# A 256-column fill by GpSimd behind each row gather of the graph layers

**Profiler page.** One profiled execution on the slowest core, in us unless ns is written; L12 is line 12 of the kernel. 1 busy time (PEld: TensorE's weight loads), 2 busy tenths in 40 slices (PEclk: granted clock), 3 DMA queues, 4 the chain that ended last, 5 costly groups with the idle time before them and its releaser, 6 DMA issues. The chain is left out here.

```text
span 5127.8 us, 76949 instructions
## 1 busy us (share of the span) xinstructions
PE 3348.7 (65%) x13714; PEld 2373.2 (46%) x13715; DVE 2396.8 (47%) x5338; ACT 1265.0 (25%) x5289; POOL 2284.4 (45%) x2343
## 2 busy tenths in 40 slices
PE   4602766667777677798745454545455547999998
PEld 3401433334444444466623333333333335898887
DVE  4502666666666666685334444444444436111111
ACT  2201333333333333342300000000000034333333
POOL 5162454555555555200455555555555540333332
PEclk9856788888888888898877777777777757999999
DMA  8442232233333333200133333333333343666665
GB/s 200 135 126 57 71 80 75 77 78 81 83 81 79 82 77 80 50 0 4 62 84 83 81 85 84 85 83 85 82 85 87 83 122 107 173 172 170 167 173 136
DMA packets 292154, 487.95 MB, mean 95 GB/s; under 512 B 145282, under 2 KB 193360, under 8 KB 291592
## 3 DMA queue, kind: packets, MB, share of 16 engines
q0 software_dynamic: 127312, 325.41, 25.9%
q1 hardware_dynamic: 155903, 158.55, 10.6%
q10 hardware_dynamic: 8880, 3.34, 0.3%
HBM read 430.09 MB, written 57.50 MB: 95 GB/s over the span
## 5 line engine op out<-in xcount | busy, mean ns | idle before, releaser
L880 POOL DMA_INDIRECT g_rows<-rows,g_recs x1856 | 1755.7, 946 | 1564.2 <-DVE g_msg L1031 896.1
L918 PE MATMUL g_pA<-g_msg,k_ident 128*128 128x264 f32 x3712 | 1100.5, 448 | 154.4 <-DVE g_msg L1031 92.9
L918 PEld LDWEIGHTS g_pA<-g_msg,k_ident 128*128 128x128 f32 x3712 | 793.6, 225 | 500.3 <-issue 360.1
L920 PE MATMUL g_pA<-g_accs,k_ident 128*128 128x264 f32 x928 | 369.4, 486 | 843.4 <-DVE g_accs L1038 529.9
L909 PE MATMUL g_pE<-g_ew,g_recT 128*128 128x512 f32 x936 | 581.6, 754 | 281.3 <-ACT g_recT L949 201.8
L1031 DVE TENSOR_TENSOR g_msg<-g_rows,g_pp 128x1024 f32 (+1 forms) x464 | 564.8, 1217 | 312.3 <-ACT g_pp L974 244.7
L920 PEld LDWEIGHTS g_pA<-g_accs,k_ident 128*128 128x128 f32 x928 | 189.3, 226 | 953.6 <-DVE g_accs L1038 583.5
L969 ACT ACTIVATE g_msg<-g_dd (+1 forms) x464 | 113.5, 245 | 1793.2 <-DVE g_dd L1077 1206.5
L909 PEld LDWEIGHTS g_pE<-g_ew,g_recT 128*128 128x128 f32 x936 | 197.6, 229 | 515.6 <-issue 479.2
L1977 PE MATMUL e_pY<-e_w,e_hT 128*128 x1632 | 374.9, 383 | 23.0 <-issue 22.4
L1966 PEld LDWEIGHTS e_pH<-e_xT,e_w 128*128 128x128 f32 x3264 | 382.5, 193 | 5.2
(11 more groups left out here) (415 smaller groups left out, 3596.0 us busy)
## 6 DMA issues: line engine op xcount, KB each, us to landing
e_w<-in_L_ffn_W SPq DMA_DIRECT2D x110, 1024.0 KB
g_rows<-rows,g_recs POOLq DMA_INDIRECT x1856
g_recs<-slots SPq DMA_DIRECT2D x468, 8.0 KB
tok<-e_xall SPq DMA_DIRECT2D x7, 910.0 KB
rows<-p_row SPq DMA_DIRECT2D x50, 119.0 KB
own<-p_row SPq DMA_DIRECT2D x50, 119.0 KB
p_x<-in_x SPq DMA_DIRECT2D x1, 5600.0 KB
own<-p_x SPq DMA_DIRECT2D x1, 5600.0 KB
```

The lines of the kernel that those rows point to most:

```text
L880: pool.indirect_dma_start(out=rows[:, r, j, :], out_offset=None, in_=rows_d, in_offset=bass.IndirectOffsetOnAxis(ap=recs[:, r, 4 * j:4 * j ...
L918: t_.matmul(pA[:, b, 0:MW], K["ident"][:], msg[:, b, j, :], start=(j == 0), stop=False)
L920: t_.matmul(pA[:, b, 0:MW], K["ident"][:], accs[:], start=False, stop=True).then_inc(agg_ok, 1)
```

**Timings so far.**

| | us |
|---|---|
| median of 3 runs | 5135.62 (5128.25 to 5138.52) |
| the profiled execution | 5129.34 |
| its span in the trace | 5127.8 |
| GpSimd busy | 2284.4 (45%) |
| VectorE busy | 2396.8 (47%) |
| TensorE matmuls busy | 3348.7 (65%) |
| ScalarE busy | 1265.0 (25%) |
| gathers of both layers: first and last start | 451.8, 4105.7 |

**Computes.**

```python
# layer 0
alpha = einsum(h_src, a_src) + einsum(h_dst, a_dst) + sum(enc * h_dst)   # per edge and head
alpha = where(alpha >= 0, alpha, 0.2 * alpha)
ex    = exp(alpha - segment_max(alpha, dst)[dst])
out   = segment_sum(h_src * (ex / segment_sum(ex, dst)[dst])[..., None], dst) + bias
# layer 1
e     = leaky(s_u[src] + s_v[dst])
probs = softmax of e over the edges with the same dst
out   = segment_sum(x[src] * probs, dst)
```

**Change tried.** Behind each gather GpSimd fills a spare buffer `beat` of 128 x 256 floats with zeros. Before each fill but the first it waits for the fill before it. Nothing reads the buffer.

```diff
+        beat = m.sb(L + "beat", [Q, 256])
...
-        dd_ok = S("dd_ok"); pp_ok = S("pp_ok"); cs_ok = S("cs_ok"); ...
+        dd_ok = S("dd_ok"); pp_ok = S("pp_ok"); beaten = S("beaten"); cs_ok = S("cs_ok"); ...
...
                             pool.indirect_dma_start(out=rows[:, r, j, :], out_offset=None, in_=rows_d,
                                                     in_offset=bass.IndirectOffsetOnAxis(ap=recs[:, r, 4 * j:4 * j + 1].bitcast(I32), axis=0)
                                                     ).then_inc(rows_in[r], 16)
+                            if not (first and r == 0 and j == 0):
+                                pool.wait_ge(beaten, 4 * C * u + C * r + j)
+                                pool.sem_inc(pace, 1)
+                            pool.memset(beat[:], 0.0).then_inc(beaten, 1)
```

More of the change, by code:

```diff
@@ L813, in graph @@
         recT_ps = S("recT_ps"); recT_ok = S("recT_ok"); enc_ok = S("enc_ok"); enc_free = S("enc_free"); lane_ok = S("lane_ok")
-        dd_ok = S("dd_ok"); pp_ok = S("pp_ok"); cs_ok = S("cs_ok"); msg_ok = S("msg_ok"); acc_ok = S("acc_ok"); agg_ok = S("agg_ok"); x_ok = S("x_ok")
+        dd_ok = S("dd_ok"); pp_ok = S("pp_ok"); beaten = S("beaten"); cs_ok = S("cs_ok"); msg_ok = S("msg_ok"); acc_ok = S("acc_ok"); agg_ok = S("agg_ok"); x_ok = S("x_ok")
         row_of = lambda ap: ap.rearrange("p a h -> p (a h)")
```

**Predicted.** The prediction took the gather-to-message slot loop, not one busy engine, as the bound; 116 rounds x 1.05 us added 122 us, up to 250 us with GpSimd-bound rounds, giving 5255 us, range 5110 to 5430 us.

**Outcome.** The kernel now needs 3.3% less time.

The kernel became faster: 4948.48 us (median of 4 runs, 4942.55 to 4961.9) against 5132.67 us, a ratio of 0.9667 (95% interval 0.9644 to 0.9691). The profiled execution has a span of 4946.0 us.

A forecast was written before the change was run, and what follows sets the result against it.

The forecast's parts named there:

- The path is a loop: Four-slot round: gather a slot, rows land, scores, message, gather again; GpSimd waits 7.7 us per round for the message multiply.
- The price of the fill: Fill behind each gather on GpSimd: 0.28 to 0.45 us more per gather, 0.35 us likely, with wait and increment.
- The failed step: Slot loop: three of four fills precede its last gather, adding 1.05 us per round, 122 us over 116 rounds.
- this gap: VectorE's 12.30 us idle before starting at 3229.18 us in the round shown, the slot coming free at 3231.46 us.
- The rival: Wider gather spacing lets slots land early, shortening VectorE's idle; 2 us less per round gives 4905 us; chance 0.18 faster.

**Why the prediction was wrong.**

The prediction was 5255 us (5110 to 5430), slower with a chance of 0.68; the kernel took 4948.48 us against 5132.67 us before.

**The cause.** The fill slows the row gathers of GpSimd from one in 1.25 us to one in 1.45 us, and so a slot, which is four gathers, from 5.0 to 5.8 us. At the faster pace the control instructions of SyncE, ScalarE and VectorE (register work, branches, semaphores) repeatedly get into stretches where each takes 0.70 us instead of some 0.02 to 0.3 us. In both graph layers 1447 of them were that slow before and 998 after. They delay the message multiply that frees a slot, and GpSimd's waits for that multiply fell from 896.1 to 322.0 us, from 497 to 236 us in layer 0 and from 399 to 86 us in layer 1. In layer 1 it was not the number of VectorE's own slow instructions that fell (489 and 482): they followed each other more closely, and a step that had one took 8.50 us instead of 10.90 us, against 4.2 us without one. Why they do is not shown.

That the pace of the gathers makes the difference, and not the fill, is shown from both sides: with a fill of one column the gathers stay 1.25 us apart and the kernel took 5155.88 us, no gain; and with no fill at all but a wait that stretches a slot to 7.3 us, 65 control instructions were slow instead of 1447. With two fills behind every fourth gather, 6.1 us per slot of four gathers, 289 were slow and the kernel took 4821.63 us. Whether the mean time per slot alone counts, or also how the pause is placed, these runs don't separate.

**What was right.** The path is a loop from the gather of a slot over its message multiply back to the gather, and GpSimd waits on it. After the change the sum over it nearly closes: GpSimd's own time grows by 1856 x 0.20 = 371 us, its waits for the multiply shrink by 574 us, together 203 us less, and both layers lost 184 us.

**The price of the fill was too high.** I estimated 0.28 to 0.45 us per gather, 0.35 us likely, from the durations of other fills. It was 0.20 us. The fill's own 0.33 us fit the estimate of 0.31 us, but it starts right at the gather's end, and the next gather 0.17 us after it, so nothing was to be added for the wait and the increment. This alone would have left the sign as it was.

**The failed step.** It is the term for the loop from a slot's gathers back to its next ones: "the loop itself grows by 3 x 0.35 = 1.05 us, and 116 x 1.05 = 122 us". It holds the rest of the loop constant while the gathers change. The rest of the loop was the part that moved. From the end of a slot's last gather to the start of its message multiply layer 1 took 18.9 us on average before and 13.9 us after, and layer 0 took 21.7 and 19.3 us. The sign was in the prediction's own evidence: VectorE idled 12.30 us, and the view put that down to "issue", that is, to no wait that the profile shows. SyncE had announced the rows at 3212.5 us, VectorE began at 3229.18 us, and in the 12.30 us before that its sequencer ran nine control instructions of 0.70 us. The prediction took this gap for part of gathering and landing, and the durations of the control instructions were not looked at.

**The rival.** The prediction named the way to the other side with 0.18: rows land together when GpSimd stops, and wider spacing lets them land early, 4905 us at 2 us per round. Its size was near (184 us over 116 rounds of four slots, 1.6 us per round), the direction right, and the mechanism wrong. Rows did not land late: in the kernel before, SyncE told of three slots at 3212.5, 3217.5 and 3222.5 us, while GpSimd was still issuing. From the end of a slot's last gather to SyncE's word took 2.2 us on average before and 2.1 us after. What ended with the burst were the slow control instructions. So the rival was near the time by luck, as far as its reason goes. Halving the gathered bytes changed nothing (layers of 1683.5 and 1535.1 us against 1662.4 and 1555.0 us), so lighter DMA traffic is not the reason either.

**What stays open.** By what the gathers slow the sequencers, the runs don't tell. The Trainium skill, Runtime: NRT & Kernel Launch (section Instruction fetch mechanics), says that a taken branch out of the fetched window stalls until its target is fetched. That alone is not it: in layer 1 the same loops with the same branches had no slow control instruction when a slot took 6.1 us, and 81 of the 1447 slow control instructions before were branches. Open is also how much of the time each slow stretch costs, since the experiments change the stretches only through GpSimd's pace. And every time here is of an execution with a span and records of its instructions. That the keeping of records takes part in the slow stretches, and so in the gain, is a rival that no run here tests.

**What to carry to other kernels.**

When an engine idles and the view says "issue", look at the durations of its control instructions in that stretch before calling it latency; many at one same long duration, on several engines at once, point at a common stall. In this kernel an engine off the bottleneck that issued small indirect DMAs back to back went with slow control instructions on the others, and pacing it may pay more than its own time costs, up to the point where the paced engine becomes the bottleneck: here 5.8 and 6.1 us per slot gained 3.3% and 5.9%, and 7.3 and 8.2 us lost 6.1% and 14%. The best of them had its pause behind a whole slot instead of behind each gather; no two kernels with the same time per slot compare the two places.

**What the hardware showed that was not expected.**

Control instructions that otherwise take some 0.02 to 0.3 us took 0.70 us each for up to 16 us on end, on SyncE, ScalarE and VectorE, while GpSimd issued gathers of 128 rows at 1.25 us. Their number fell with the time per slot of four gathers (5.0 us per slot: 1447 to 1503 of them; 6.1 us: 289; 7.3 us: 65; 8.2 us: 1), and in one execution it did not fall with the bytes (1503 at 196 MB, 1447 at 325 MB).

A fill of GpSimd behind a gather started at the gather's end and cost 0.20 us of its 0.33 us, and one of 0.11 us cost nothing. A second fill that waited for the first started 0.15 us after it, and the gather behind it 0.46 to 0.71 us after that, against 0.17 us behind a single fill: two fills of 0.2 us cost 0.8 us (8.2 us per slot instead of 5.0 us).
